# A graph network's second layer: node transposes and self product moved into the edge stage

### Which function is being tuned?

```python
def _gcn_layer(x, src, dst, ew, Ws, bs, Wn, bn, bias):
    n = x.shape[0]
    msg = x[src] * ew[:, None]
    agg = jax.ops.segment_sum(msg, dst, num_segments=n)
    agg = agg + x
    cnt = jax.ops.segment_sum(jnp.ones_like(ew), dst, num_segments=n) + 1.0
    neigh = agg / cnt[:, None]
    out = x @ Ws.T + bs + neigh @ Wn.T + bn + bias
    return jnp.where(out > 0, out, NEG_SLOPE * out)
...
for l in range(N_LAYERS):
    x = _gcn_layer(x, src, dst, social_edge_weights, W_self[l], b_self[l], W_neigh[l], b_neigh[l], layer_bias[l])
return x @ W_agg.T + b_agg
```

### What does the change do?

The second layer's edge stage gets a side task, `RowsAhead`. For each of its 49 groups it loads two groups of node rows, turns them on TensorE, copies the turned tiles out with ScalarE, multiplies them by the self weights on TensorE, adds the bias with VectorE, and stores both results to DRAM: the turned rows in `rows_turned`, the self product with bias in `near_rows`. The node stage of this layer is a new function, `last_nodes`, that loads both instead of the rows, makes no first transpose, and multiplies by the neighbours' half of the weights alone (128 columns).

```diff
+class RowsAhead:
+    def __init__(self, ph, sh, table, weight, biases, rows_turned, near_rows):
+        assert NG == 2 * EG
+        self.sh, self.table, self.weight, self.biases = sh, table, weight, biases
+        self.rows_turned, self.near_rows, self.n_bias = rows_turned, near_rows, biases.shape[0]
+        self.W, self.bias = ph.sb("node_w", [P, D]), ph.sb("node_bias", [P, D])
+        self.bias_rows = ph.sb("node_bias_rows", [P, self.n_bias, D])
+        self.x = ph.sb("node_x", [P, R, 2 * T, D])
+        self.hT, self.near = ph.sb("node_hT", [P, 2, 2, GW]), ph.sb("node_near", [P, 2, 2, T * D])
+        self.psU, self.psN = ph.ps("psU", [P, 2, GW]), ph.ps("psN", [P, 2, GW])
+        self.weights_in, self.bias_set = ph.sem("node_weights_in"), ph.sem("node_bias_set")
+        self.loaded = [ph.sem(f"node_rows_in{s}") for s in range(R)]
+        self.turned, self.hT_ready, self.product, self.near_ready = (ph.sem(n) for n in (
+            "node_turned", "node_hT_ready", "node_product", "node_near_ready"))
+        self.hT_kept, self.near_kept = ([ph.sem(f"node_{n}_kept{s}") for s in range(2)] for n in ("hT", "near"))
...
+    def load(self, sp, g, s, k, back):
+        if back == R:
+            sp.wait_ge(self.turned, 2 * (g - R + 1))
+        for half in range(2):
+            rows = self.x[:, s, half * T:(half + 1) * T, :].rearrange("p j d -> p (j d)")
+            sp.dma_start(rows, table_rows(self.table, g * 2 + half)).then_inc(self.loaded[s], 16)
+    def store(self, sp, g, s, k, back):
+        sp.wait_ge(self.hT_ready, 2 * (g + 1))
+        columns = self.rows_turned[:, bass.ds(g * (2 * GW), 2 * GW)]
+        sp.dma_start(columns, self.hT[:, s % 2, :, :].rearrange("p h c -> p (h c)")).then_inc(self.hT_kept[s % 2], 16)
+        sp.wait_ge(self.near_ready, 2 * (g + 1))
+        for half in range(2):
+            sp.dma_start(table_rows(self.near_rows, g * 2 + half), self.near[:, s % 2, half, :]).then_inc(self.near_kept[s % 2], 16)
...
+    def tensor_parts(self, pe):
+        def turn(half):
+            def turn(g, s, k, back):
+                if half == 0:
+                    pe.wait_ge(self.loaded[s], (k + 1) * 32)
+                if back:
+                    pe.wait_ge(self.hT_ready, 2 * (g - 1) + half + 1)
+                for j in range(T):
+                    i = pe.transpose(self.psU[:, half, j * P:(j + 1) * P], self.x[:, s, half * T + j, :], self.sh.ident[:, :])
+                i.then_inc(self.turned, 1)
+            return turn
+        def multiply(half):
+            def multiply(g, s, k, back):
+                pe.wait_ge(self.hT_ready, 2 * g + half + 1)
+                if back:
+                    pe.wait_ge(self.near_ready, 2 * (g - 1) + half + 1)
+                for j in range(T):
+                    c = slice(j * P, (j + 1) * P)
+                    i = pe.matmul(self.psN[:, half, c], self.hT[:, s % 2, half, c], self.W[:, :], start=True, stop=True)
+                i.then_inc(self.product, 1)
+            return multiply
+        return turn(0), turn(1), multiply(0), multiply(1)
+    def scalar_parts(self, nc, act, passed):
+        def keep(half):
+            def keep(g, s, k, back):
+                if back >= 2:
+                    wait_apart(act, self.hT_kept[s % 2], (k * (R // 2) + s // 2) * 16, passed)
+                    wait_apart(act, self.product, 2 * (g - 2) + half + 1, passed)
+                act.wait_ge(self.turned, 2 * g + half + 1)
+                nc.scalar.activation(self.hT[:, s % 2, half, :], self.psU[:, half, :], ACT.Copy).then_inc(self.hT_ready, 1)
+            return keep
+        return keep(0), keep(1)
+    def vector_parts(self, nc, dve, passed):
+        def near_out(half):
+            def near_out(g, s, k, back):
+                if back >= 2:
+                    wait_apart(dve, self.near_kept[s % 2], (k * (R // 2) + s // 2) * 32, passed)
+                dve.wait_ge(self.product, 2 * g + half + 1)
+                by = self.bias[:, :].unsqueeze(1).to_broadcast([P, T, D])
+                nc.vector.tensor_tensor(tiled(self.near[:, s % 2, half, :]), tiled(self.psN[:, half, :]), by, ALU.add
+                                        ).then_inc(self.near_ready, 1)
+            return near_out
+        return near_out(0), near_out(1)
+def sum_edges(nc, sh, so, tag, table, weight, scale=False, norm=False, ahead=None):
 
 
     with ExitStack() as ctx:
@@ -825,18 +925,25 @@
         summed, part_ready, product = ph.sem("summed"), ph.sem("part_ready"), ph.sem("product")
         carried, stored = ph.sem("carried"), ph.sem("stored")
         carry = ph.sb("carry", [P, 1])
+        nodes = RowsAhead(ph, sh, table, *ahead) if ahead else None
 
         block = ctx.enter_context(nc.Block())
 
         @block.sync
         def _(sp):
             sp.dma_start(W[:, :], weight).then_inc(weights_in, 16)
+            if nodes:
+                nodes.load_weights(sp)
 
             def load(g, s, k, back):
                 if back == R:
                     sp.wait_ge(gathered[s], k * 64)
                 sp.dma_start(end[:, s, :], so.sources[:, bass.ds(g * T, T)]).then_inc(ends_in[s], 16)
-            over_groups(sp, EG, (load, 0))
+            if nodes:
+                over_groups(sp, EG, (load, 0), (lambda *g: nodes.load(sp, *g), 0), (lambda *g: nodes.store(sp, *g), 4))
+                nodes.wait_stored(sp)
+            else:
+                over_groups(sp, EG, (load, 0))
 
         @block.gpsimd
         def _(pool):
@@ -909,6 +1016,10 @@
             if norm:
                 over_groups(dve, EG, (count, 0), (measure, 0), *([(factors, 1)] if scale else []),
                             (owners, 1), (invert, 0), (centre, 0))
+            elif nodes:
+                nodes.set_bias(nc, dve)
+                near0, near1 = nodes.vector_parts(nc, dve, passed)
+                over_groups(dve, EG, (owners, 0), (near0, 1), (near1, 1))
             else:
                 over_groups(dve, EG, (owners, 0))
 
@@ -934,7 +1045,12 @@
                 if back >= 2:
                     pe.wait_ge(stored, g - 1)
                 pe.matmul(psO[:, s % 2, :], W[:, :], part[:, s % 2, :], start=True, stop=True).then_inc(product, 1)
-            over_groups(pe, EG, (add_up, 0), (multiply, 1))
+            if nodes:
+                pe.wait_ge(nodes.weights_in, 32)
+                turn0, turn1, near0, near1 = nodes.tensor_parts(pe)
+                over_groups(pe, EG, (turn0, 0), (turn1, 0), (add_up, 0), (near0, 0), (near1, 0), (multiply, 1))
+            else:
+                over_groups(pe, EG, (add_up, 0), (multiply, 1))
 
         @block.scalar
         def _(act):
@@ -964,7 +1080,8 @@
                 wait_apart(act, carried, g + 1, passed)
                 nc.scalar.activation(column, psO[:, s % 2, 0:1], ACT.Identity, bias=carry[:, :])
                 nc.scalar.activation(so.sums[:, bass.ds(at + 1, GW - 1)], psO[:, s % 2, 1:GW], ACT.Copy).then_inc(stored, 1)
-            over_groups(act, EG, *([(take_root, 0)] if norm else []), (sums_out, 1), (store, 2))
+            turned = nodes.scalar_parts(nc, act, passed) if nodes else ()
+            over_groups(act, EG, *([(take_root, 0)] if norm else []), (sums_out, 1), *((part, 0) for part in turned), (store, 2))
 
 
 def table_rows(table, g):
@@ -1417,6 +1534,135 @@
                 act.wait_ge(stored[s], 16 * -(-(NG - s) // R))
 
 
+def last_nodes(nc, sh, so, tag, rows_turned, near_rows, weight, res_table, wa, ba, out):
+    R = 4
+    with ExitStack() as ctx:
+        W, WA, BA = ph.sb("weight", [P, D]), ph.sb("w_last", [P, D]), ph.sb("b_last", [P, D])
+        hT, near, h, res, new = (ph.sb(n, [P, R, T * D]) for n in ("hT", "near", "h", "res", "new"))
+        h2T = ph.sb("h2T", [P, 2, GW])
+        psP, psT2, psO = ph.ps("psP", [P, 2, GW]), ph.ps("psT2", [P, GW]), ph.ps("psO", [P, GW])
+        spread = Spread(ph, sh, so, R)
...
+            def load(g, s, k, back):
+                spread.load(sp, g, s, back)
+                if back == R:
+                    sp.wait_ge(product, g - R + 1)
+                sp.dma_start(hT[:, s, :], rows_turned[:, bass.ds(g * GW, GW)]).then_inc(hT_in[s], 16)
+                if back == R:
+                    sp.wait_ge(combined, g - R + 1)
+                sp.dma_start(near[:, s, :], table_rows(near_rows, g)).then_inc(near_in[s], 16)
+            def load_res(g, s, k, back):
+                if back == R:
+                    sp.wait_ge(added, g - R + 1)
+                load_input(sp, res[:, s, :], res_table, g, res_in[s])
+            over_groups(sp, NG, (load, 0), (load_res, 2), ring=R)
...
+            def combine(g, s, k, back):
+                dve.wait_ge(product, g + 1)
+                wait_apart(dve, near_in[s], (k + 1) * 16, passed)
+                if back == R:
+                    dve.wait_ge(turned2, g - R + 1)
+                for j in range(T):
+                    c = slice(j * D, (j + 1) * D)
```

(124 more changed lines are left out.)

### What does the profiler show before the change?

One profiled execution on the slowest core, in us unless ns is written; L12 is line 12 of the kernel. 1 busy time (PEld: TensorE's weight loads), 2 busy tenths in 40 slices (PEclk: granted clock), 3 DMA queues, 4 the chain that ended last, 5 costly groups with the idle time before them and its releaser, 6 DMA issues. The chain is left out here.

```text
span 4483.3 us, 82597 instructions
## 1 busy us (share of the span) xinstructions
PE 3435.9 (77%) x17292; PEld 2363.4 (53%) x17292; DVE 3168.9 (71%) x11417; ACT 2023.7 (45%) x4453; POOL 2670.0 (60%) x3536
## 2 busy tenths in 40 slices
PE   4665566999777999956796999988888886965542
PEld 2332233888434999933585555544444444655542
DVE  8776676888433888866676888858888886666552
ACT  5776234888333333323333888845555553320000
POOL 0566574222575555567555777656666666747766
PEclk9998798999998999989998999999999998997766
DMA  0332112555212555521496666555555552224433
GB/s 16 102 89 63 44 51 72 164 163 164 71 51 72 183 189 189 188 62 51 137 339 212 210 212 210 191 164 182 187 186 182 182 184 67 53 62 61 57 51 28
DMA packets 404092, 576.20 MB, mean 129 GB/s; under 512 B 111678, under 2 KB 192744, under 8 KB 403894
## 3 DMA queue, kind: packets, MB, share of 16 engines
q1 hardware_dynamic: 275416, 381.30, 26.6%
q0 software_dynamic: 72128, 91.02, 9.5%
q10 hardware_dynamic: 56448, 102.79, 6.6%
HBM read 379.60 MB, written 195.25 MB: 128 GB/s over the span
## 5 line engine op out<-in xcount | busy, mean ns | idle before, releaser
L1019 POOL COPY nodes_cut<-sums_by_node 128x128 f32 x1568 | 502.4, 361 | 499.7 <-PE nodes_psK L1030 405.7
L929 PE MATMUL edges_psS<-edges_own,edges_x 128*128 128x512 f32 (+3 forms) x1176 | 394.3, 484 | 296.9 <-issue 124.1
L929 PEld LDWEIGHTS edges_psS<-edges_own,edges_x 128*128 128x128 f32 x1176 | 232.2, 207 | 553.0 <-issue 449.7
L1600 POOL DMA_INDIRECT edges_x<-x,edges_ends x392 | 373.1, 952 | 134.5 <-issue 114.0
L2217 POOL DMA_INDIRECT out<-attend_sum_sums,attend_sum_to x196 | 328.1, 1674 | 147.4 <-DMA out<-attend_sum_sums,attend_sum_to 68.5
L253 PE MATMUL attend_sum_psS<-attend_sum_msg,attend_sum_eq 128*128 128x128 f32 x1568 | 232.6, 322 | 205.7 <-DVE attend_sum_msg L2172 205.7
L1243 PE MATMUL nodes_psP<-nodes_weights,nodes_hT 128*128 128x256 f32 x1568 | 373.2, 381 | 0.0
L253 PEld LDWEIGHTS attend_sum_psS<-attend_sum_msg,attend_sum_eq 128*128 128x128 f32 x1568 | 227.2, 236 | 211.0 <-DVE attend_sum_msg L2172 163.2
L707 POOL DMA_INDIRECT sorted_records<-spread_records,spread_to x196 | 192.3, 981 | 235.9 <-DVE spread_to L640 180.6
L1044 PE MATMUL nodes_psP<-nodes_sum_rows,nodes_place 128*128 128x128 f32 x2352 | 331.7, 284 | 0.0
L1039 ACT ACTIVATE nodes_sum_rows<-nodes_psK 128x512 f32<-128x512 f32 x392 | 233.0, 594 | 195.2 <-PE nodes_psK L1030 195.2
(11 more groups left out here) (288 smaller groups left out, 9094.5 us busy)
## 6 DMA issues: line engine op xcount, KB each, us to landing
nodes_rank_row<-rank_rows SPq DMA_DIRECT2D x392, 128.0 KB
x<-nodes_new ACTq DMA_DIRECT2D x196, 256.0 KB, 4.5
above_rows<-nodes_above_mean SPq DMA_DIRECT2D x98, 260.0 KB, 4.3
h<-nodes_h ACTq DMA_DIRECT2D x98, 256.0 KB, 2.9
nodes_x<-h SPq DMA_DIRECT2D x98, 256.0 KB
nodes_x<-x SPq DMA_DIRECT2D x98, 256.0 KB
edges_node_x<-x SPq DMA_DIRECT2D x98, 256.0 KB, 3.0
rows_turned<-edges_node_hT SPq DMA_DIRECT2D x49, 512.0 KB
```

The source lines that it names most:

```text
L929: i = pe.matmul(psS[:, s % 2, 0:w], x[:, s, j, :], own[:, s % 2, j, 0:w], start=j == T - 1, stop=j == 0)
L1019: i = nc.gpsimd.tensor_copy(self.cut[:, s % 2, j * P:(j + 1) * P], self.so.sums[:, bass.ds(at, P)])
L1600: pool.indirect_dma_start(x[:, s, j, :], None, table, at).then_inc(gathered[s], 16)
```

### How long did it take before?

| what | value |
|---|---|
| time, median of 3 | 4488.79 us (4485.55 to 4498.0) |
| time of the profiled execution | 4485.0 us |
| its span | 4483.3 us |
| TensorE (PE) busy over the span | 3435.9 us, 77% |
| VectorE (DVE) busy | 3168.9 us, 71% |
| ScalarE (ACT) busy | 2023.7 us, 45% |
| GpSimd (POOL) busy | 2670.0 us, 60% |
| DMA traffic | 576.20 MB, mean 129 GB/s |

### What did the forecast say?

The prediction took the node stage as bound by TensorE and the edge stage by GpSimd's gathers, then by TensorE and DMA together. Its sum was 4489 - 92 + 48 = 4445 us, with a range of 4400 to 4485 us.

### Faster or slower?

Change in run time: -1.5%.

| | before | after |
|---|---|---|
| time, median | 4488.4 us (4 runs) | 4421.47 us (4419.1 to 4425.59, 4 runs) |
| ratio | | 0.9848, 95% interval 0.9831 to 0.9865 |
| span of the profiled execution | 4483.3 us | 4416.9 us |

The change makes the program 67 us faster, with a forecast of 44. The page of the kernel after: the span, TensorE's busy time (its share of the span, instructions), and the DMA traffic, which grew from 576 to 679 MB.

What follows compares the result with a forecast made beforehand.

Steps and rivals of the forecast that it cites:

- The node stage's term: Node stage: TensorE-bound, 4.79 us a group falls to 3.85 us; 98 x 0.94 = 92 us saved.
- three engines near their limits: Node stage: TensorE and DMA need 3.5 us each, VectorE 4.0 less 0.68 us; so 3.85 us a group expected.
- The edge stage's term: Second layer's edge stage: 5.13 us a group, bound by GpSimd's gathers, grows to 6.1 us; 48 us added.
- the step that the stage would be bound by TensorE and DMA together: Edge stage: turns from gather-bound to bound by TensorE (5.7 us) and DMA (5.5 us); 6.1 us a group.
- The limit of DMA: Edge stage: 4.5 us for the side task's traffic plus 1.0 us for the gathers, 5.5 us a group.
- the 0.4 us added on top: Edge stage: 6.1 us a group expected, where TensorE needs 5.7 us and DMA 5.5 us.
- The way to the other side: Delayed gathers: edge stage 7.4 us a group (+111 us), node stage 4.1 us (-68 us), 4532 us; slower: chance 0.09.
- the sum: Whole program: 4489 - 92 (node stage) + 48 (edge stage) = 4445 us.

### Why was the prediction right, and where its terms were off?

**The main cause.** The node stage was bound by TensorE, and the change takes 12 of its 44 units of 128 columns a group away (a float32 product counts two, a turn one). The stage fell from 458.5 to 361.3 us between its first and its last residual addition, 4.73 to 3.72 us a group on the mean. With only the 256-column product put back, which gives TensorE 8 of the units again and leaves the work of DMA and VectorE as it is, it took 418.1 us and the whole program 4476.8 us instead of 4421.5. The rival, that VectorE's lost bias addition and TensorE's lost turn brought the gain, would have left the stage under 375 us and falls with this. The other 4 units are the four turns. In mid-stage, the first weight loads of the product follow each other after 4.83 us in the kernel before and after 4.38 us with the wide product put back, 0.45 us less. The loads of four turns take 0.44 us. The bias addition left together with the turns, but there was nothing for it to give: between 1500 and 1840 us TensorE's weight loads waited for another engine or DMA for 0.3 us in all in the kernel before, and with the wide product put back no such wait shows. The kernel before, weight loads of the product in two groups that follow each other (start, duration):

```profile
1701.27 1.60 PEld L1243 LDWEIGHTS nodes_psP<-nodes_weights,nodes_hT 128*128 128x128 f32 x8
1706.10 1.60 PEld L1243 LDWEIGHTS nodes_psP<-nodes_weights,nodes_hT 128*128 128x128 f32 x8
```

**The node stage's term** was 98 groups of 0.94 us, 92 us; it measured 97. The forecast went from 4.79 us a group to 3.85; in mid-stage the steps are 4.83 and 3.76 us. It gave TensorE 3.5 us for the 32 units that are left, and DMA 3.5 us too, and both were right: TensorE's loads take 3.56 us, and DMA, 0.92 busy, comes to 3.46 us. On top of TensorE it allowed 0.35 us, for three engines near their limits, and that was too much: the step is 0.20 us longer than the loads. All weight loads of one group of the kernel after, and the wait ahead of it:

```profile
1703.27 0.42 PEld L1147 LDWEIGHTS nodes_psK<-ident,nodes_cut 128*128 128x128 f32 x4 [0.52 <-POOL nodes_cut L1136]
1703.65 0.97 PEld L1625 LDWEIGHTS nodes_psP<-nodes_weight,nodes_hT 128*128 128x128 f32 x8
1704.55 0.97 PEld L1161 LDWEIGHTS nodes_psP<-nodes_sum_rows,nodes_place 128*128 128x128 f32 x8
1705.44 0.97 PEld L1646 LDWEIGHTS nodes_psO<-nodes_w_last,nodes_h2T 128*128 128x128 f32 x8
1706.33 0.47 PEld L1637 LDWEIGHTS nodes_psT<-ident,nodes_h 128*128 128x128 f32 x4
1706.77 0.47 PEld L1147 LDWEIGHTS nodes_psK<-ident,nodes_cut 128*128 128x128 f32 x4
1707.21 0.97 PEld L1625 LDWEIGHTS nodes_psP<-nodes_weight,nodes_hT 128*128 128x128 f32 x8
```

From 1703.65 to 1707.21 nothing waits: each 8 loads of a product are followed by the next line after 0.89 us and each 4 loads of a turn after 0.44 us, 111 ns a unit, against 110 ns (4.83 us for 44 units) before. The other 0.20 us are such waits as the first line's, 0.52 us for the tiles that GpSimd cuts out of the sums: they come to 16.5 us between 1500 and 1840 us, 0.18 us a group. DMA has a part in them. With the self product's rows loaded for four groups only, DMA fell from 0.92 to 0.81 busy, these waits from 16.5 to 10.8 us, and the stage by 7 us, to 354.4 us. Two other runs with an unchanged node stage took 366 and 367 us, so the part is 7 to 12 us. That a faster GpSimd would give back the rest was not tried.

The Trainium skill's page "Perfetto Trace Analysis", section "Identifying the Most-Contended Engine", says that matmul busy time is a poor measure of TensorE's headroom and the busy share of LDWEIGHTS a better one. The trace agrees: of the mid-stage step of 3.76 us the loads of a group without a wait fill 3.56 us, 0.95. Weight loads are busy 320 of 340 us, 0.94, while matmuls are shown busy 329 of 340 us, 0.97.

**The edge stage's term** was 48 us, from 6.1 us a group, and it measured 21. This is the step that was mis-sized. That TensorE would need 5.7 us (52 units) was right: 35 groups in 200 us are 5.7 us, with TensorE busy throughout. Two things were wrong. First, the step that the stage would be bound by TensorE and DMA together, for 0.4 us a group more than either. With the side task's stores cut to 1 partition of 128, the program took 4422.2 us, no less, though DMA fell to 0.47 busy. With three quarters of the self product left out it took 4397.0 us, and the gathers ran at their old pace, 249.8 us from first to last, with all the traffic and DMA busy 1.00. The limit of DMA had been put at 5.5 us a group, from the share that the same volume took in the fourth block; here it kept up with 5.1 us. No run shows a cause for the 0.4 us added on top, which is 20 us of the 48. At 5.7 us the stage costs 49 x 0.57 = 28 us, and leaving out most of the product gave back 28.0 us between the first gather and the first residual addition. Second, the forecast had no term for the entry of the node stage. With the gathers at the old pace, the stretch from the first gather to the first residual addition is 7.0 us shorter with the new node stage (284.9 against 291.9 us), 6.0 of it behind the last gather; 28 less 7 is the 21 measured. What of the new node stage makes its entry shorter was not tried.

Nor is the 355 GB/s of that run shown to be a limit. The same run between 1280 and 1420 us, and the last 20 us of these (busy times, granted clock, DMA share and GB/s, as in the table of windows above):

```profile
1280.00:1420.00 140.00, 125.44 (x606) 84.03 (x607) 74.20 (x163) 75.44 (x168) 106.78 (x109) 1.00 1.01 362
1400.00:1420.00 20.00, 18.68 (x95) 12.75 (x94) 11.11 (x24) 11.01 (x25) 15.20 (x16) 1.00 1.03 375
```

The Trainium skill's page "DMA: Bandwidth & Descriptors", section "Specifications", gives about 358 GB/s as the HBM limit of one core. The measurement differs: this core moved 362 GB/s over 140 us and 375 GB/s over 20 us, so 358 was no ceiling here.

**The way to the other side**, bursts that delay the gathers, did not come: without nearly all of its stores the changed kernel took 4422.2 us, no less than with them, and with all of its traffic but less TensorE work the gathers kept their old pace. Nor did the node stage stop at 4.1 us a group for want of DMA; it went on to 3.76 in mid-stage with DMA 0.92 busy.

**What the sum left out** is small: +3.0 us at the edge stage's entry (from the last store of the stage before to the first gather 8.6 instead of 5.6 us; the new weight loads stand ahead of the first indices in the same queue, which was not tried separately), and +4.8 us ahead of everything that the change touches. All five traces of changed kernels show the first gather of the program at 479.9 to 485.4 us against 476.5, and there is only one trace of the kernel before; whether that is scatter or a cost of the larger program is open.

### What carries over to other kernels?

Work that is needed anyway can be moved out of a stage bound by an engine into one where that engine waits. The price is what the receiving stage grows beyond its own bound: here 24 units went into a stage with room for about 20, and each group of it costs 0.57 us for the 2.0 us that two node groups save. Count the engine's stream in units of columns at the pace that the trace shows, and check the busiest other resource by a run that takes it away before adding an allowance for it.

### What did the runs show of the hardware?

A DMA share near 1.00 did not mark the limit: the same stage moved 326 GB/s at 0.97 and 355 GB/s at 1.00 with 12 TensorE units a group fewer, and in stretches of that run the share was shown as 1.01 and 1.03, at 362 and 375 GB/s.

VectorE's leaky relu, an operation that reads its 128 x 512 tile from SBUF twice, took 1365 ns on average in the node stage before and 736 ns after, though it is the same instruction on the same shape. In the kernel before it starts while GpSimd adds the last bias. Timeline (start, duration) of the kernel before:

```profile
1599.76 1.27 POOL L1212 TENSOR_TENSOR nodes_new<-nodes_new,nodes_b_last 128x512 f32<-128x512 f32 x1 [1.79 <-DVE nodes_new L1193]
...
1600.19 1.39 DVE L1197 SCALAR_TENSOR_TENSOR nodes_h<-nodes_h 128x512 f32<-128x512 f32 x1
```

And of the kernel after, where it starts when that addition has ended, beside GpSimd's copies of the cut tiles:

```profile
1599.27 1.27 POOL L1611 TENSOR_TENSOR nodes_new<-nodes_new,nodes_b_last 128x512 f32<-128x512 f32 x1 [0.63 <-DVE nodes_new L1601]
...
1600.56 1.71 POOL L1136 COPY nodes_cut<-sums_by_node 128x128 f32 x4
...
1601.10 0.78 DVE L1593 SCALAR_TENSOR_TENSOR nodes_h<-nodes_h 128x512 f32<-128x512 f32 x1
```

Before, 0.84 us of the relu lie beside GpSimd's addition, which ends at 1601.03 us, and the relu ends 0.55 us later, by then beside GpSimd's next copies. In the first layer's node stage of the same kernel, where GpSimd makes no such addition, the relu takes 684 ns (median, 800 to 1100 us):

```profile
L1197 DVE SCALAR_TENSOR_TENSOR nodes_h<-nodes_h x75: 682/684/690, 802.6 to 1099.3; 128x512 f32<-128x512 f32 x75
```

So the addition, with the copies behind it, costs the relu 0.70 us (a median of 1387 ns in mid-stage against 684). The mean of 736 ns after mixes relus of about 0.68 us, with nothing of GpSimd's beside them, and of 0.77 us, beside its copies. The Trainium skill's page "SBUF — State Buffer", section "Who interferes with whom", says that a VectorE instruction with two SBUF inputs contends with a GpSimd instruction that reads SBUF. The two traces agree: the relu took 0.70 us longer where it started beside the addition, and 0.09 us longer beside the copies alone. In the kernel before it cost the stage no time that the trace shows, since TensorE's weight loads did not wait. VectorE's work in the node stage fell by 1.2 us a group with it (0.84 of 4.83 us busy before, 0.76 of 3.76 after), where the forecast had counted the 0.68 us of the bias addition alone.
